# A hybrid eight-layer kernel: scan outputs formed transposed, C's norm spread by matmul, the head table inside the convolution, short stages merged

## The chip, the cores and the metric

One core of one Trainium2 chip runs the whole model as one program. The metric is the device time of one execution in microseconds (us). The engines are TensorE (PE in the profile; its weight loads are PEld), VectorE (DVE), ScalarE (ACT), GpSimd (POOL) and SyncE (SP), which mostly issues DMAs.

## The reference

The input x has 8 sequences of 256 tokens with 256 features. Eight layers follow each other, each as x = x + f(layernorm(x)):

```
x += attn_a(ln(x))     # 16 heads of 128, 64 slots; out = o_n * g * sigmoid(g) @ Wo.T
x += ffn(ln(x))        # ternary weights, groups of 64: w + (q*scale - w), q = clip(round(w/scale), -1, 1)
x += ssm(ln(x))        # L0_attn_b, below
x += ffn(ln(x))        # the same ternary weights again
x += small_attn(ln(x)) # one head of 256, adds its own normalised input too
x += moe(ln(x))        # 64 experts, 6 a token
x += gqa(ln(x))        # 16 heads in 4 groups; out = ctx @ w_dense.T
x += moe(ln(x))
```

The state-space layer has 24 heads of 64 features with 64 states:

```
x, z = split(rmsnorm(h) @ in_proj_w.T + in_proj_b);  x = silu(causal_conv4(x))
dt, B, C = split(x @ x_proj_w.T + x_proj_b);  B /= max(|B|, 1e-12);  C /= max(|C|, 1e-12)
a = exp(clip(A_log, -2.3, -0.01) * softplus(dt));  beta = 2 ** clip(log2_beta, -2, 2)
per step t: u_red = B*mean(x); surprise = mean(((1-a)*u_red)**2) / (ema + 1e-6)
  alpha = clip(base + (1-base)*relu(tanh(beta*surprise)), 0.01, 0.999)
  state = alpha*state + (1-alpha)*B x^T;   y = C . state
out = h + res_gate * ((y * silu(z)) @ out_proj_w.T + out_proj_b)
```

## The kernel before, in words

All activations stay in SBUF: `g.x` holds the 2048 tokens as 16 tiles of 128 tokens by 256 features, `g.xT` the normalised features of the stage, transposed. Each stage is a block of its own; a block ends when all its engines have ended, and within a block each engine has its order written out by hand, with semaphores between engines. There is no planner. An F32 matmul shows as two records; where precision has to be kept at the speed of F32R, an operand is split into a high and a low half (`high` = rounded to F32R by ACT, `low` = the rest by DVE) and three F32R products replace the F32 one (`PARTS`).

**Scan** (`scan_block`, L1393, once for each half of the sequences). A round is one pair of heads of one sequence (`m` or `n`, 256 tokens); 12 pairs times 4 sequences make 48 rounds in each half. The loop is pipelined: in a round TensorE projects B and C of the next round in 12 chunks of 6 F32R matmuls (`project_bc`, L1564) and puts between the chunks, in an order written out by hand, the small work: turn_y (L1629) of the round before, the squares for the norms (L1596), products C.B (L1603 and L1604), the output projection (L1635), z (`project_z`, L1577), the spread of alpha over columns (L1611), the outputs of two heads (L1620 to L1622), and the turn of x (L1587). The products use two tiles of 64 rows, one for each head. The outputs of a head are token rows by 64 columns: the decayed products `ad` are the stationary operand, x's 64 columns the moving one. DVE scales them by 1/|C| (L1795), multiplies by the gate of z (L1797), TensorE turns the result and ACT copies it (`yzT`, L1690) for the output projection. POOL takes the powers that make 1/|B| (L1530) and 1/|C| (L1536), and copies x for z (`copy_x`, L1516). Every fourth round begins a new pair of heads: its B and C weights are split anew, by ACT (L1681) and DVE (`split_low`, L1731), in three groups. SP loads the weights of the pair after.

**Before the scan** of each half come the convolution (`conv_block`, L1168: 12 chunks of 128 channels; TensorE L1208, ACT and DVE as a pipeline over chunks, `keep_low` L1280 last) and the head table (`surprise_block`, L1293: dt and the head means as sums over all 12 chunks by L1333, a turn, and a chain of DVE and ACT steps with exponentials and a logarithm). The scan's own weights and constants are loaded at its start.

**Ternary weights** (`ternary_block`, L856): once for gate_up (4 groups of 1024 columns), once for the projection (2 groups). DVE casts to bf16, ACT takes magnitude and sign, DVE the group means, the threshold and the scale, POOL multiplies by the sign (L924), DVE subtracts and adds, ACT copies, TensorE turns, ACT stores. `keep_block` then writes both to DRAM for the second feed-forward layer, in a block of its own.

**Norm** (`norm_block`, L172): before the state-space and small attention layers, whose residual is the normalised input, POOL also rewrites all 16 tiles of `g.x` (L265).

**Attention outputs.** The first attention (`attn_a_block`, 64 rounds) and the grouped one (`gqa`, 32 rounds) project their outputs with F32 matmuls (L593 and L2639). **End:** the last expert layer sums in quarters (L2486); a block of its own then stores the output.

## Time and profile before

| What | us |
|---|---|
| Median of 3 runs | 4585.17 (4583.56 to 4591.77) |
| The profiled execution | 4583.6 |
| Its span, first to last instruction | 4581.9 |
| TensorE, DVE busy | 3882.0 (85%), 2571.9 (56%) |
| ACT, POOL busy | 1480.3 (32%), 1083.6 (24%) |
| Mean granted TensorE clock | 0.934 |

The profile is of one execution. The busy share is an average over stages with different limits, so the rows below go by stretches of the span, counted in us from its start. Starts and durations are of records; matmuls are pipelined and their ends are modelled, so the distance between the starts of successive records tells more than their durations. "Idle before" is the time that the engine stood still just ahead of a group of instructions, and the name behind the arrow is what ended most of it.

### The profile page before, as it was taken

To read this page: it belongs to the slowest core of one execution; us is meant where nothing else is said; L and a number is where in the kernel's file an instruction comes from. 1 tells how busy PE (TensorE), PEld (TensorE's weight loads), DVE (VectorE), ACT (ScalarE), POOL (GpSimd) and SP (SyncE) were. 2 spreads that over 40 slices of the span, in tenths; PEclk is the share of its full clock that TensorE was granted. 3 is DMA by queue.
4 is the path that set the end of the run, shared out by engine and by line. 5 is a ranking of instruction groups with operands and counts; after the bars stand their busy time and mean duration, and the time that the engine had idled before them with its cause. 6 is when DMAs were issued, how large, how long until landed. Compare 5 with 4: busy or idle time off the path is not lost. (4 is left out here: it accounts for less than half of the span.)

```text
span 4581.9 us, 74011 instructions
## 1 busy us (share of the span) xinstructions
PE 3882.0 (85%) x26062; PEld 3363.6 (73%) x26062; DVE 2571.9 (56%) x5668; ACT 1480.3 (32%) x4473; POOL 1083.6 (24%) x1710
## 2 busy tenths in 40 slices
PE   7999999993765999999499999986768589998685
PEld 5888888882634999997299999965645378887353
DVE  6777777774764555555655555573363344444632
ACT  3444444442542222222422222243212144443121
POOL 1111111101021333332033333313017500000175
PEclk9999999996887999999799999988889899998898
DMA  1000000000001000000010000000149700001497
GB/s 59 11 9 9 9 10 9 8 1 28 28 14 44 33 32 32 32 32 22 23 46 32 32 32 32 32 28 10 55 129 257 173 20 1 1 1 51 130 254 173
DMA packets 148533, 221.79 MB, mean 48 GB/s; under 512 B 25977, under 2 KB 102457, under 8 KB 147530
## 3 DMA queue, kind: packets, MB, share of 16 engines
q1 hardware_dynamic: 123434, 177.86, 12.1%
q0 software_dynamic: 24864, 40.91, 4.8%
q8 instruction: 133, 2.18, 0.2%
q14 instruction: 102, 0.84, 0.1%
HBM read 182.22 MB, written 36.50 MB: 48 GB/s over the span
## 5 line engine op out<-in xcount | busy, mean ns | idle before, releaser
L1564 PE MATMUL ssm_pBC<-ssm_x_inner_high,ssm_w_bc_high 128*128 128x256 f32 x2304 | 701.6, 305 | 38.1 <-DVE ssm_w_bc_low L1731 38.1
L1564 PE MATMUL ssm_pBC<-ssm_x_inner_high,ssm_w_bc_low 128*128 128x256 f32 x2304 | 644.5, 280 | 0.0
L1564 PE MATMUL ssm_pBC<-ssm_x_inner_low,ssm_w_bc_high 128*128 128x256 f32 x2304 | 644.2, 280 | 0.0
L1564 PEld LDWEIGHTS ssm_pBC<-ssm_x_inner_high,ssm_w_bc_high 128*128 128x128 f32 x2304 | 435.7, 189 | 40.9 <-issue 38.3
L1564 PEld LDWEIGHTS ssm_pBC<-ssm_x_inner_low,ssm_w_bc_high 128*128 128x128 f32 x2304 | 436.9, 190 | 2.4
L1564 PEld LDWEIGHTS ssm_pBC<-ssm_x_inner_high,ssm_w_bc_low 128*128 128x128 f32 x2304 | 434.1, 188 | 0.0
L2350 POOL DMA_INDIRECT x_rows<-moe_exp_out,moe_token_of_slot x128 | 203.1, 1586 | 74.0 <-issue 37.6
L839 POOL TENSOR_TENSOR attn_a_oss_eps<-attn_a_oss,attn_a_eps_o 128x4 f32<-128x4 f32 x64 | 12.7, 198 | 872.2 <-ACT attn_a_sqo L750 872.2
L2341 POOL DMA_INDIRECT moe_exp_xe<-xn_rows,moe_token_of_slot x128 | 133.4, 1042 | 271.1 <-issue 148.0
L303 POOL TENSOR_TENSOR ssm_carrier<-all_ones 128x1 f32<-128x1 f32 x96 | 39.2, 409 | 659.2 <-PE ssm_pG L1587 659.2
L1705 ACT ACTIVATE ssm_BC<-ssm_pBC,ssm_bc_bias_now 128x256 f32<-128x256 f32 x96 | 45.4, 473 | 431.3 <-PE ssm_pBC L1564 431.3
L2378 PE MATMUL moe_exp_H<-moe_w,moe_exp_xeT 128*128 128x352 f32 x512 | 176.9, 469 | 1.1 <-issue 1.1
L1741 DVE COPY ssm_ssq<-ssm_pG 128x8 f32<-128x8 f32 x96 | 16.0, 166 | 283.0 <-PE ssm_pG L1596 283.0
L1746 DVE SCALAR_TENSOR_TENSOR all_x<-ssm_pY,ssm_res_gate,all_x 128x512 f32<-128x512 f32 x96 | 72.1, 751 | 152.4 <-PE ssm_pY L1635 152.4
L1530 POOL TENSOR_TENSOR ssm_inv<-ssm_ssq_bounded,ssm_minus_half 128x4 f32<-128x4 f32 x96 | 97.6, 1017 | 245.9 <-DVE ssm_ssq_bounded L1742 245.9
L776 ACT ACTIVATE attn_a_v<-attn_a_VG 128x256 f32<-128x256 f32 x128 | 49.1, 383 | 322.4 <-PE attn_a_VG L498 322.4
L2760 DVE TENSOR_REDUCE gqa_nmax<-gqa_M 128x1 f32<-128x128 f32 x128 | 37.3, 292 | 190.0 <-PE gqa_M L2617 190.0
L1208 PE MATMUL ssm_conv_ps<-all_xT,ssm_conv_w 128*128 128x512 f32 x192 | 93.8, 641 | 49.4 <-ACT ssm_conv_xp L1224 25.8
L2444 DVE SCALAR_TENSOR_TENSOR moe_exp_sg<-moe_exp_th,moe_exp_H 128x176 f32<-128x176 f32 x128 | 43.3, 338 | 161.5 <-ACT moe_exp_th L2420 161.5
L694 DVE TENSOR_TENSOR attn_a_og<-attn_a_on,attn_a_gs 128x512 f32<-128x512 f32 x64 | 44.3, 693 | 158.2 <-ACT attn_a_on L759 158.2
L2452 DVE TENSOR_SCALAR moe_exp_out<-moe_exp_Y,moe_exp_xe 128x256 f32<-128x256 f32 x128 | 61.9, 484 | 126.8 <-PE moe_exp_Y L2392 124.0
L1772 DVE TENSOR_TENSOR_SCAN ssm_decay<-ssm_pAL,ssm_start 128x256 f32<-128x256 f32 x192 | 130.8, 682 | 2.0 <-PE ssm_pAL L1611 2.0
(519 smaller groups left out, 11750.6 us busy)
## 6 DMA issues: line engine op xcount, KB each, us to landing
moe_w<-in_w13T SPq DMA_DIRECT2D x128, 352.0 KB, 4.1
ssm_w_bc<-in_xw_bc SPq DMA_DIRECT2D x78, 512.0 KB, 4.8
moe_w<-in_w2T SPq DMA_DIRECT2D x128, 192.0 KB, 4.9
attn_a_w_stage<-in_w_qkvg SPq DMA_DIRECT2D x56, 128.0 KB, 2.2
xn_rows<-moe_first_xn SPq DMA_DIRECT2D x2, 2560.0 KB, 9.6
x_rows<-moe_route_zero_rows SPq DMA_DIRECT2D x2, 2176.0 KB, 8.7
x_rows<-all_x SPq DMA_DIRECT2D x2, 2048.0 KB, 8.5
all_x<-x_rows SPq DMA_DIRECT2D x8, 512.0 KB, 7.0
```

What stands on the lines that cost most here:

```text
L694: V.tensor_tensor(og[:], on[:], gs[r % 4][:].rearrange("p t u d -> p u t d"), ALU.mult).then_inc(og_ready, 1)
L776: F(v[m % 3][:, t], VG[:, 0], ACT.Copy)
L1208: last = nc.tensor.matmul(ps[c % 2][t][:], w[c % RW][:, k, :], g.xT[:, k, at:at + NT], start=(k == 0), stop=(k == KD - 1))
L1530: G.tensor_tensor(inv[:, 0].rearrange("p t u -> p (t u)"), q8[:, 0].rearrange("p t u -> p (t u)"), small8[:, 0:4], ALU.pow).then_inc(inv_r ...
L1564: last = mm(pBC[q][:, h, :], ws[w_part][:, k, h, :], xm[x_part][:, k, ds((m % HB) * SEQ, SEQ)], start=(k + h + w_part + x_part == 0), stop ...
L1705: st.mark(F(BC[q][:, 0, :], pBC[q][:, 0, :], ACT.Identity, bias=bias[0]))
L1746: V.scalar_tensor_tensor(out=xt_, in0=pY[:].rearrange("p (t d) -> p t d", t=TPB), scalar=rg[:], in1=xt_, op0=ALU.mult, op1=ALU.add).then_i ...
L1772: st.mark(V.tensor_tensor_scan(d[:, 0:SEQ], pAL[:, u, :], start[:], 0.0, ALU.mult, ALU.add))
L2341: nc.gpsimd.indirect_dma_start(out=xe[e % GATHERED][:], out_offset=None, in_=xn_rows, in_offset=bass.IndirectOffsetOnAxis(ap=idx[:, e:e + ...
L2350: nc.gpsimd.indirect_dma_start(out=x_rows[e % SUMS], out_offset=bass.IndirectOffsetOnAxis(ap=idx[:, e:e + 1], axis=0), in_=out[e % OUTS][: ...
L2378: last = mm(H[e % 2][:], xeT[e % 2][:, k, :], w13[e % WEIGHTS][:, k, :], start=(k == 0), stop=(k == KD - 1))
L2452: V.tensor_scalar(out[e % OUTS][:], Yp[e % 2][:], xe[e % GATHERED][:, D + e:D + e + 1], 0.5, ALU.mult, ALU.mult).then_inc(y_kept, 1)
```

## The change

- Scan: z is formed as features by tokens (one matmul of 256 columns for each of two feature blocks, `wz_now` being POOL's copy of a pair's weights, made once for each pair); x needs no copy for it any more. The outputs become features by tokens: x's 64 columns are stationary, the decayed products moving, and head u writes the partitions 64u to 64u+63 of `pY`. Because tokens now lie along the columns, 1/|C| is spread by eight records of matmul into the other half of `pY` (`spread_norm`), DVE multiplies it by the gate (`gn`) and the outputs by that. No turn of y and no copy by ACT follow. `split_low` of a new pair's third group moves ahead of the squares' copy on DVE.
- Head table: its sums are added chunk by chunk in the convolution (`head_sums`, three chunks behind), into two PSUM tiles; exponentials and the rest are spread over the start of the scan block. The scan's weights are loaded during the convolution.
- Ternary: both matrices go through one pipeline of six groups with three load buffers; ACT casts, DVE multiplies by the sign, POOL does nothing. The store to DRAM goes from POOL's queue during the next norm.
- Norm with residual: POOL rewrites 6 tiles, DVE the other 10.
- Output projections of both attentions: three F32R products with split halves of weights and context.
- End: each quarter is stored as soon as it is summed.

The core of the diff:

```diff
                 def project_z():
-                    for t in range(TPB):
-                        for k in range(KD):
-                            last = mm(pZ[:, t, :], xc[q][:, k, t * P:(t + 1) * P],
-                                      wz[:, ds((m // HB) % 2, 1), k, :]..., start=(k == 0), stop=(k == KD - 1))
+                    pe.wait_ge(wz_ready, m // HB + 1)
+                    for k in range(KD):
+                        last = mm(pZ[:], wz_now[:, k, :], g.xT[:, k, ds(half * HT + (m % HB) * SEQ, SEQ)],
+                                  start=(k == 0), stop=(k == KD - 1))
-                def outputs(u):
-                    pe.wait_ge(ad_ready[u], n + 1)
-                    mm(y0, ad[u][:, 0, :], xt[p][:, 0, d], start=True, stop=True)
-                    mm(y1, ad[u][:, 1, :], xt[p][:, 0, d], start=True, stop=False)
-                    last = mm(y1, ad[u][:, 2, :], xt[p][:, 1, d], start=False, stop=True)
-                def turn_y():
-                    pe.wait_ge(yz_ready, n)
-                    for t in range(TPB):
-                        last = tr(pY[:, t * P:(t + 1) * P], yz[:, t, :], g.ident[:])
+                def spread_norm():
+                    pe.wait_ge(invc_ready, n + 1)
+                    wait(pe, x_added, n)
+                    for t in range(TPB):
+                        for u in range(2):
+                            last = mm(pY[u * DM:(u + 1) * DM, SEQ + t * P:SEQ + (t + 1) * P],
+                                      inv[:, 1, t, u:u + 1].to_broadcast([P, DM]), g.ident[:], start=True, stop=True)
+                def outputs():
+                    for u in range(2):
+                        pe.wait_ge(ad_ready[u], n + 1)
+                    pe.wait_ge(gn_ready, n + 1)
+                    for u in range(2):
+                        mm(pY[d, 0:SEQ], xt[p][:, 0, d], ad[u][:, 0:2, :], start=True, stop=False)
+                    for u in range(2):
+                        last = mm(pY[d, P:SEQ], xt[p][:, 1, d], ad[u][:, 2, :], start=False, stop=True)
-                part(range(0, 2)); turn_y(); part(range(2, 3))
+                part(range(0, 3))
                 squares(); products(0); products(1) ...
                 project_z(); spread_alpha()
+                spread_norm()
-                part(range(6, 10)); outputs(0); part(range(10, 11)); outputs(1)
+                part(range(6, 11)); outputs()
                 part(range(11, 12)); turn_x()
...
         # DVE, a round
+                if fresh:
+                    split_low(m // HB, 2)
                 ... copies of the squares, the residual add ...
-                if fresh:
-                    split_low(m // HB, 2)
                 ... alpha, z, the scans and ad of both heads ...
+                    V.tensor_tensor(gn[:], pY[:, SEQ:2 * SEQ], gz[p][:], ALU.mult).then_inc(gn_ready, 1)
                 ... the gate of the next round ...
-                    st.done(V.tensor_tensor(yv, pY[:, 0:SEQ]..., inv[:, 1]..., ALU.mult))
-                    V.tensor_tensor(yz[:], yz[:], gz[p][:], ALU.mult).then_inc(yz_ready, 1)
+                    V.tensor_tensor(yzT[:], pY[:, 0:SEQ], gn[:], ALU.mult).then_inc(yz_ready, 1)
...
         # convolution, TensorE
+            def head_sums(c):
+                pe.wait_ge(low_done, c + 1)
+                for i in two:
+                    for w_part, x_part in ((0, 0), (0, 1), (1, 0)):
+                        last = nc.tensor.matmul(pt[i][:], wts[w_part][:, c, :], xm[x_part][:, c, i * NT:(i + 1) * NT], ...)
+            for c in range(CM + 3):
+                if c < CM:
+                    project(c)
+                if c >= 3:
+                    head_sums(c - 3)
```

## Rows read from the trace of the kernel before

**Rows 1.** Windows by stage: window, length, busy (records) by engine, clock, DMA.

```profile
1074.95:1160.50 85.55, 11.81 (x48) 9.41 (x48) 39.51 (x54) 24.49 (x24) 15.59 (x6) 0.51 0.21 74
1278.60:1313.50 34.90, 6.76 (x32) 4.64 (x32) 13.47 (x48) 8.46 (x32) 29.00 (x31) 0.64 0.00 1
1313.50:1399.70 86.20, 46.55 (x96) 18.82 (x96) 72.97 (x62) 53.23 (x60) 0.12 (x2) 0.84 0.08 19
1399.70:1448.54 48.84, 20.31 (x80) 10.36 (x81) 11.21 (x30) 8.25 (x12) 4.03 (x11) 0.67 0.23 64
1448.54:2160.60 712.06, 693.50 (x5760) 674.99 (x5760) 382.61 (x949) 171.19 (x421) 233.29 (x523) 0.99 0.09 31
3656.00:4191.00 535.00, 507.26 (x3264) 448.02 (x3264) 252.30 (x826) 228.92 (x772) 19.30 (x21) 0.98 0.03 11
4573.58:4581.90 8.32, 0.00 (x0) 0.00 (x0) 0.00 (x0) 0.00 (x0) 0.00 (x0) 0.50 0.76 252
```

**Rows 2.** Timeline of TensorE, one scan round: start, length, line, records.

```profile
2692.53 1.05 PE L1577 MATMUL ssm_pZ<-ssm_w_z,ssm_xc 128*128 x8
2693.42 0.60 PE L1611 MATMUL ssm_pAL<-all_ident,ssm_alpha 128*128 128x128 f32 x4
2693.78 0.36 PE L1564 MATMUL ssm_pBC<-ssm_x_inner_high,ssm_w_bc_high 128*128 128x256 f32 x1
2693.98 0.28 PE L1564 MATMUL ssm_pBC<-ssm_x_inner_low,ssm_w_bc_high 128*128 128x256 f32 x1
...
2696.69 0.33 PE L1620 MATMUL ssm_pY<-ssm_xt,ssm_ad 128*128 128x64 f32 x2
...
2697.27 0.36 PE L1564 MATMUL ssm_pBC<-ssm_x_inner_high,ssm_w_bc_high 128*128 128x256 f32 x1
...
2701.03 0.38 PE L1629 MATMUL ssm_pY<-all_ident,ssm_yz 128*128 128x128 f32 x2
...
2702.83 0.71 PE L1603 MATMUL ssm_pA<-ssm_BC 64*128 64x256 f32 x4
2703.37 0.39 PE L1604 MATMUL ssm_pA<-ssm_BC 64*128 64x128 f32 x4
2703.69 1.13 PE L1635 MATMUL ssm_pY<-ssm_w_out,ssm_yzT 128*128 x4
2704.47 0.47 PE L1564 MATMUL ssm_pBC<-ssm_x_inner_high,ssm_w_bc_high 128*128 128x256 f32 x1
```

**Rows 3.** One scan by line (two groups); DVE's and POOL's timelines, pair's first round.

```profile
L1564 PEld LDWEIGHTS ssm_pBC<-ssm_x_inner_high,ssm_w_bc_low 128*128 128x128 f32 x1152 | 216.8, 188 | 0.0
...
L1611 PE MATMUL ssm_pAL<-all_ident,ssm_alpha 128*128 128x128 f32 x192 | 29.5, 276 | 12.9 <-DVE ssm_alpha L1757 12.9
...
2705.53 1.22 DVE L1731 TENSOR_TENSOR ssm_w_bc_low<-ssm_w_bc,ssm_w_bc_high 128x1024 fp32r<-128x1024 f32 x1
...
2703.56 1.02 POOL L1530 TENSOR_TENSOR ssm_inv<-ssm_ssq_bounded,ssm_minus_half 128x4 f32<-128x4 f32 x1 [1.85 <-DVE ssm_ssq_bounded L1742]
...
2705.52 2.08 POOL L1536 TENSOR_TENSOR ssm_inv<-ssm_ssq_bounded,ssm_minus_half 128x4 f32<-128x4 f32 x1
```

**Rows 4.** Quantisation by line: count, busy us, mean ns, idle before.

```profile
L952 DVE TENSOR_TENSOR L_ffn_quant_gu_hat<-L_ffn_quant_gu_magnitude,L_ffn_quant_gu_thr 128x1024 f32<-128x1024 f32 x4 | 4.9, 1225 | 0.1
...
L936 DVE CAST L_ffn_quant_gu_wb<-L_ffn_quant_gu_w 128x1024 bf16<-128x1024 f32 x4 | 2.8, 688 | 6.4 <-DMA L_ffn_quant_gu_w<-in_L_ffn_w_gate_up 6.4
```

**Rows 5.** Residual norm ahead of the state-space layer, by line.

```profile
L265 POOL TENSOR_SCALAR all_x<-all_x,ssm_norm_work 128x256 f32<-128x256 f32 x16 | 19.6, 1234 | 0.1
```

**Rows 6.** Timeline of the head table, all engines.

```profile
1407.58 0.76 DVE L1367 TENSOR_TENSOR ssm_tab_w_low<-ssm_tab_w,ssm_tab_w_high 128x576 fp32r<-128x576 f32 x1
...
1428.05 0.68 ACT L1346 ACTIVATE ssm_tab_dmT<-ssm_tab_ps,ssm_tab_b 48x512 f32<-48x512 f32 x1 [7.56 <-PE ssm_tab_ps L1333]
...
1428.78 0.69 PE L1338 MATMUL ssm_tab_T<-all_ident,ssm_tab_dmT 48*128 48x48 f32 x8 [0.77 <-ACT ssm_tab_dmT L1346]
```

**Rows 7.** Grouped attention by line, TensorE.

```profile
L2639 PE MATMUL gqa_Y<-gqa_w_dense,gqa_cT 128*128 128x256 f32 x512 | 121.1, 379 | 0.0
```

More of the change, by code:

```diff
@@ L720, in step @@
                     mask_w2()
+                if late and (n - 1) % BATCH == 0:
+                    split_wo((n - 1) // BATCH)
                 if front:
@@ L804, in step @@
                     keep_ogT()
+                if late and (n - 1) % BATCH == 0:
+                    split_wo((n - 1) // BATCH)
                 if front:
@@ L887, in _ @@
             def _(sp):
[L888 to L892 removed]
+                for r, (source, u, _) in enumerate(whole):
+                    wait(sp, cast, r - 2)
+                    sp.dma_start(w32[r % 3][:].rearrange("p (u n) -> p u n", u=u), source).then_inc(loaded[r % 3], 16)
             @block.scalar
@@ L914, in _, with keep @@
-                for i in two:
-                    wait(act, stored[i], (groups + 1 - i) // 2)
-            @block.gpsimd
-            def _(pool):
-                for r in range(groups):
-                    i, c = r % 2, r // 2
-                    pool.wait_ge(hat_ready[i], c + 1)
-                    pool.wait_ge(abs_ready[i], 2 * c + 2)
-                    nc.gpsimd.tensor_tensor(hat[i][:], hat[i][:], sign[i][:], ALU.mult).then_inc(signed[i], 1)
+                def keep(r):
+                    _, u, to = whole[r]
+                    act.wait_ge(turned, r + 1)
+                    F(to, ps[r % 2][:].rearrange("p (u k n) -> p u k n", u=u, n=P), ACT.Copy).then_inc(stored, 1)
@@ new lines, in start @@
+                def start(r):
+                    i = r % 2
+                    act.wait_ge(loaded[r % 3], (r // 3 + 1) * 16)
+                    wait(act, quantised, r - 1)
+                    F(wb[i][:], w32[r % 3][:], ACT.Copy).then_inc(cast, 1)
+                    act.wait_ge(cast, r + 1)
+                    wait(act, hat_ready, r - 1)
+                    F(pos[i][:], wb[i][:], ACT.Abs).then_inc(abs_ready, 1)
+                    F(sign[i][:], wb[i][:], ACT.Sign).then_inc(sign_ready, 1)
@@ L926, in _ @@
+                start(0)
+                for r in range(groups):
+                    if r + 1 < groups:
+                        start(r + 1)
+                    act.wait_ge(quantised, r + 1)
+                    wait(act, turned, r - 1)
+                    F(w_out[r % 2][:], wq[r % 2][:], ACT.Copy).then_inc(out_ready, 1)
+                    if r >= 1:
+                        keep(r - 1)
+                keep(groups - 1)
+                act.wait_ge(stored, groups)
             @block.vector
@@ L1041, in project @@
                     last.then_inc(y_half, 1)
-                if reloaded is not None:
-                    pe.wait_ge(reloaded, 32)
+                if again:
+                    pe.wait_ge(moved, 32)
                 for i in range(STEPS + CH + LATE):
@@ L1170, in conv_block @@
+def conv_block(nc, g, a, s, xm, half, tab, weights):
     two = range(2)
@@ L1186, in conv_block @@
     dve_steps = s.sem("dve_steps")
+    M2 = 2 * HM
+    hv, coef, ab = tab.values, tab.coef, tab.ab
+    wt = s.sb("w_tab", [P, CM, M2])
+    wts = [s.sb(f"w_tab_{n}", [P, CM, M2], F32R) for n in ("high", "low")]
+    bt = s.sb("b_tab", [M2, 1])
+    dmT = s.sb("dmT", [M2, HT])
+    pt = [s.ps(f"pt{i}", [M2, NT]) for i in two]
+    T = s.ps("T", [P, HTILES, M2])
+    tab_loaded, zeroed, wt_high, wt_low, clamped, exps, tab_out, tab_kept, turned, dm_kept = (s.sem(n) for n in (
+        "tab_loaded", "zeroed", "w_tab_high", "w_tab_low", "clamped", "exps", "tab_out", "tab_kept", "turned", "dm_kept"))
     with nc.Block() as block:
@@ L1642, in part @@
                             project_bc(k)
-                part(range(0, 2))
-                if tail:
-                    turn_y()
-                part(range(2, 3))
+                part(range(0, 3))
                 if back:
@@ L1996, with moe_layer @@
 SUMS = 2
-def moe_layer(nc, g, a, layer, dram):
+def moe_layer(nc, g, a, layer, dram, out=None):
     xn_rows, x_rows = dram
@@ L2460, in _, with sum_block @@
                         gated(e - 1)
-def sum_block(nc, g, layer, x_rows):
+def sum_block(nc, g, layer, x_rows, out=None):
     QT = TILES // 4
```

644 lines of the change are left out of this document (328 added, 316 removed).

## The prediction

> **What bounds the kernel now.** I read the windows by stage first [rows 1]. The scan (712 us in each half of the sequence, twice) has TensorE busy for 97% of its time at a granted clock of 0.99, DVE for 54%: it is the bound there, so what the change adds to or takes from TensorE's queue in a round counts in full, 96 times. The other stages that the change touches are bound otherwise. In the weight quantisation TensorE is busy 12 of 85.6 us and DVE 39.5: a chain of handovers. In the stage between convolution and first scan matmul (48.8 us) nothing is busy half the time: loads, the head table and loads again, in a row. In the residual norm POOL is busy 29 of 34.9 us. In the convolution DVE is (73 of 86 us), and TensorE has room. In the grouped attention TensorE is again (507 of 535 us), DVE less than half. The last window is a store alone. So after the windows come the TensorE timeline of one scan round [rows 2] and, for each short stage, the row of what ends last in it.
>
> **The scan round, which decides.** z, as eight records of 128 columns, takes 0.89 us (2692.53 to 2693.42); as four of 256 columns it streams the same, so nothing. Spreading alpha takes 0.36, and the next F32R record needs 0.20 where an ordinary one needs 0.118 (23 of them between 2693.98 and 2696.69): a return from plain F32 costs 0.08. An `outputs` of six records takes 0.58 (2696.69 to 2697.27), with its return 0.66, and there are two: 1.32. turn_y, two transposes at 2701.03 between two F32R records, takes about 0.21 with its return, and goes.
>
> The new outputs are two tiles of 64 columns, each with two records of 256 and two of 128 moving columns. The trace holds no such column tiles side by side. The nearest rows are the products, which have just this number of records and columns, in two tiles of 64 rows: 0.86 (2702.83 to 2703.69). At 0.111 for 128 columns and 0.22 for 256 they would be 1.32 one after another, 0.66 two at a time; I read that as two at a time with 0.2 for entering and leaving the tiled array. By that row the new outputs are 0.86 + 0.08 = 0.94: -0.38. spread_norm is eight records of 128 columns, new: pairwise 0.44, plus 0.2, plus a return that alpha's group used to pay, in all +0.73 with alpha's own last record drained. Sum per round: 0.73 - 0.38 - 0.21 = +0.14, times 96 = **+13 us**. Bounds: side by side with no entry cost, -0.28 a round, -27; strictly one after another, 1.38 for outputs and 0.96 for the norm, +0.81 a round, +78; that with entry costs, +118. I take the products' row because these are the same records.
>
> By the Trainium skill (TensorE: Matmul & The Clock Gate, "Part 3: Packing small matmuls") three column tiles gave 2.38 times one, close to row tiles; scaled to two that is some 1.6, an estimate, and the outputs would be near 0.82, which agrees with the products' 0.86; no run here shows it for columns.
>
> Are the operands there in time? gn needs the norm from TensorE, which is 3.5 us (five chunks of six records at 0.118) ahead of the outputs, and both of them now wait for the last decayed factor of the second head and for gn, one DVE pass later, where the first head's went ahead. TensorE reaches them about when gn is written. I put this at nothing, with up to 0.3 a round (+29) if gn is late. yz's turn, ACT's copy and POOL's copy of x go from ACT, PE and POOL: the copy of the weights (once in four rounds) replaces the last. None of those ends a round.
>
> In the first round of each new pair TensorE waits for alpha: 12.9 us in one half, in 11 rounds and the entry [rows 3]. The rows beneath show why: split_low's 1.22 us on DVE and, begun at the same moment, POOL's second power taking 2.08 instead of 1.02 as the first. Moving split_low ahead of the sums puts it before POOL's powers: the sums come 0.6 later, POOL is not held for 1.06. Net -0.4, 22 times: **-9** (bounds: 0 and -22). The tail of each half loses a turn, a copy and a DVE pass: **-3** for both.
>
> **Head table in the convolution.** From the end of the convolution to the first scan matmul, 48.8 us, twice [rows 1]. What stays of it at that place: the last chunk's six sums (1.4), ACT's copy (0.68), eight turns (0.69) [rows 6] and a DVE copy (estimated at 0.6), a block boundary (estimated at 1), then ACT's split (about 1.1) and DVE's (1.22, [rows 3]) of the first third of the weights, 6.7 in all, with a lower clock and handovers 8.6; the exponentials move beside the first round's 72 projections, whose 8.5 us hide them. In the convolution DVE, its bound, gets the difference of w_tab (0.76, [rows 6]), its copy (estimated at 0.5), small ones, and waits a little on ACT: +2.4; TensorE gets six records of 512 columns a chunk, 1.4 us at 0.118 for 256; it idles 39.7 of 86.2 us, 3.3 in each of 12 chunks, but the sums wait on DVE's low half, and the next projection is queued behind them: +2. So -48.8 + 8.6 + 4.4 - 1.0 (loads no longer at the entry) = -36.8 a half, **-73.6**. Bounds: -84 with all of it hidden; -50, if the clock that is granted in the convolution (0.84 now) falls and TensorE's 3.9 (46.6 over 12) and 1.4 us a chunk become longer than DVE's 6.1 (73 over 12).
>
> **Quantisation as one pipeline.** Per group DVE has a reduction, a threshold, two products, the difference and the sum, and takes the sign product from POOL (2.6 there): with 1.22 for each full pass, 0.69 for a pass that writes bf16, as the cast [rows 4], and 0.5 estimated for the small ones, 1.22 + 0.5 + 4 x 1.22 + 0.69 = 7.3, with handovers 7.5, times six = 45. In front of it 6.4 for the first load [rows 4] and two ACT passes; behind it a copy, eight turns, a copy and a boundary, 5. Together 58.5 for 85.6: **-27**. The store of the weights goes to POOL's queue, beside norm and feed-forward, and is waited for at their end: nothing. Bounds: -35 (three buffers hide the ends) and -15 (ACT, with five passes of 1.05 a group, out of order with DVE).
>
> **Residual norms.** POOL's sixteen updates of 1.23 us [rows 5] are the end of the norm of this stage and of another like it; six stay (7.4), ten go to DVE, whose 48 instructions of the stage take 13.5 us in all, 0.3 each [rows 1], behind its own work. The end is then that of DVE and ACT, about 8 earlier than the norm's end less a little: -11.5 and -12, **-23.5** (bounds -10, if POOL is held by DVE and each of its passes takes 2, and -25).
>
> **F32R output projections.** Grouped attention: sixteen F32 records of 256 columns a round (512 in 32 rounds, [rows 7]) become 24 F32R ones, 16 x 0.215 = 3.44 against 24 x 0.118 = 2.83 [rows 2], -0.6 in each of 32 rounds; DVE's four new passes fit its idle half, the split of weights in the first four rounds costs 3: **-15** (bounds -19 and 0). The first attention has 8 such records in each of 64 rounds: -0.3, at most -20; but there the chain over DVE's normalisation has hardly any slack, and DVE gets a pass more a round and a split in eight rounds: **-4** (bounds -20 and +6).
>
> **End.** Four stores, of which three run beside the last loads: of 8.3 us [rows 1] **-5.5** (bounds -3 and -6.5).
>
> **Sum.** The profiled execution took 4583.6 (span 4581.9, 1.7 around it). +13 -9 -3 -73.6 -27 -23.5 -15 -4 -5.5 = -147.6: 4436.0 by that execution; the median shown is 1.6 above it, so 4437.6. I forecast **4438 us**.
>
> **Rivals.**
> *Column tiles one after another.* For it: no row shows them in pairs, and a tile of 64 columns shares all its rows with the other. Against it: the products do run in pairs. The scan term is +78 instead of +13, or +118 with entry costs: 4503 to 4543.
> *Weight loads exposed: slower than before.* A record in a column tile could find the loading of its 64 weight columns not hidden behind the matmul before, because both use all the rows. The rows that bear on it: TensorE's loads take 0.19 at 128 columns [rows 3] and in the present queue are hidden, even at the distance of 0.11 that z's records have [rows 2]. Sixteen of the records a round are concerned; each paying 0.19 in a strict row adds 3.04 to +0.81, 96 x 3.85 = +370: 4795. It decides from 1.7 us a round (161 us of gains elsewhere over 96); at 0.1 for each pair the time is only some 80 later, 4518. The Trainium skill says on the page and in the part named above that weight loads overlap running matmuls only where the row groups differ; column tiles don't differ in them, and by that rule this rival would be the forecast. Against the rule speaks that matmuls of the full array, which all share their rows, have hidden loads throughout this round.
> *The clock of the convolution falls* or the first head sums hold its projections: the table's gain is -50 and not -73.6, and with gn late by 0.3 a round, 4490.
> *Tiles free of entry costs:* 4398.
> *The change doesn't do what it says* in the scan only: the outputs wait for gn in every round, which is the +29 above, 4467.
>
> **How the numbers follow.** The forecast's case has 0.56 (own range 4415 to 4468, the gn wait inside it); no entry costs 0.10; one after another 0.19; the convolution's clock 0.10; exposed loads 0.05. The range 4390 to 4525 leaves out part of the first rival's upper half, the exposed loads and a little below. A change under 0.2% (9 us), about what a measurement of this kernel can't tell from none, needs about +150 beyond the sum: 0.02; slower 0.04; faster 0.94.
>
> **What would show it.** In the changed trace: the two tiles' output records starting in pairs, two almost at once, and about 0.9 from the first to the next F32R record; a scan round near 14.4; first rounds of a pair with a TensorE wait of 0.6; from the last low half of the convolution to the first scan matmul under 10 us; quantisation near 58; the residual norm's last update on POOL no longer its end. Wrong it would be first by records of the column tiles in single file.

## The result, and the profile after

The changed kernel takes 4458.4 us (median of 4 runs, 4456.2 to 4461.1) where the kernel before took 4585.4 beside it (4583.6 to 4591.8): ratio 0.972, interval 0.970 to 0.974. 126.6 us of span went, 4581.9 to 4455.3; the forecast's sum was 147.6. The time lies 20 above the forecast of 4438, inside the forecast case's own range of 4415 to 4468.

Read by stage first. These are the windows of the changed kernel: window, length, busy us and records of TensorE, its weight loads, DVE, ACT and POOL, granted clock, DMA share, GB/s. In order: quantisation, residual norm, convolution with the table, what stays between it and the first scan matmul, one scan, grouped attention, the end.

```profile
1077.70:1133.40 55.70, 11.81 (x48) 9.41 (x48) 42.95 (x54) 29.72 (x30) 0.00 (x0) 0.50 0.18 57
1251.90:1275.00 23.10, 7.05 (x32) 4.90 (x32) 17.67 (x58) 8.47 (x32) 17.23 (x21) 0.62 0.00 1
1275.00:1374.70 99.70, 74.14 (x176) 32.24 (x176) 75.68 (x72) 55.71 (x64) 0.16 (x3) 0.81 0.16 40
1374.70:1378.90 4.20, 0.01 (x1) 0.04 (x1) 2.55 (x5) 2.95 (x4) 2.88 (x7) 0.50 0.00 0
1378.90:2097.40 718.50, 708.90 (x5664) 644.28 (x5664) 366.40 (x965) 158.68 (x377) 185.36 (x440) 0.99 0.09 31
3551.30:4071.60 520.30, 490.06 (x3520) 445.12 (x3520) 306.99 (x958) 233.28 (x776) 19.21 (x21) 0.97 0.03 11
4450.00:4455.30 5.30, 0.00 (x0) 0.00 (x0) 0.00 (x0) 0.00 (x0) 0.00 (x0) 0.50 0.71 251
```

Held against the kernel before, and, for stages that stand twice, with the second one added. Here a stage runs from its first to its last instruction, where the windows of [rows 1] and above lie a little beside them: the grouped attention is 535.4 and 519.0 us, and the end, counted from the end of the last sum, 9.7 and 5.3.

| stage | measured change, us | forecast |
|---|---|---|
| first attention | +2.7 | -4 |
| quantisation | -29.8 | -27 |
| residual norms (two) | -11.8 and -15.7 | -23.5 |
| convolution and table, up to the scan (two) | -31.1 and -31.3 | -73.6 |
| scan (two halves) | +12.3 | +1 (13 - 9 - 3) |
| grouped attention | -16.4 | -15 |
| end, behind the last sum | -4.4 | -5.5 |
| all other stages | -1.1 | 0 |

Three lines are short by 29.2 together: the scan by 11.3, the table by 11.2, the first attention by 6.7. The rest is 8.2 better than forecast.

**A scan round.** The timeline of TensorE in the changed kernel, from the products of one round to the outputs of the next (start, length, line, output from inputs, records):

```profile
1628.20 0.71 PE L1631 MATMUL ssm_pA<-ssm_BC 64*128 64x256 f32 x4
...
1629.06 1.13 PE L1666 MATMUL ssm_pY<-ssm_w_out,ssm_yzT 128*128 x4
1629.84 0.47 PE L1595 MATMUL ssm_pBC<-ssm_x_inner_high,ssm_w_bc_high 128*128 128x256 f32 x1
1630.14 0.29 PE L1595 MATMUL ssm_pBC<-ssm_x_inner_low,ssm_w_bc_high 128*128 128x256 f32 x1
...
1632.06 0.29 PE L1595 MATMUL ssm_pBC<-ssm_x_inner_high,ssm_w_bc_low 128*128 128x256 f32 x1
1632.18 1.03 PE L1606 MATMUL ssm_pZ<-all_xT,ssm_w_z_now 128*128 128x256 f32 x4
1633.05 0.60 PE L1639 MATMUL ssm_pAL<-all_ident,ssm_alpha 128*128 128x128 f32 x4
1633.58 0.66 PE L1647 MATMUL ssm_pY<-all_ident,ssm_inv 128*64 128x128 f32 x8
1634.17 0.39 PE L1595 MATMUL ssm_pBC<-ssm_x_inner_high,ssm_w_bc_high 128*128 128x256 f32 x1
...
1637.70 0.28 PE L1595 MATMUL ssm_pBC<-ssm_x_inner_high,ssm_w_bc_low 128*128 128x256 f32 x1
1637.91 0.65 PE L1657 MATMUL ssm_pY<-ssm_ad,ssm_xt 128*64 128x256 f32 x4
1638.40 0.39 PE L1660 MATMUL ssm_pY<-ssm_ad,ssm_xt 128*64 128x128 f32 x4
1638.71 0.39 PE L1595 MATMUL ssm_pBC<-ssm_x_inner_high,ssm_w_bc_high 128*128 128x256 f32 x1
```

The column tiles run in pairs: eight norm records take 0.59 to the next F32R record (1633.58 to 1634.17), the four of 256 columns and four of 128 of the outputs 0.80 (1637.91 to 1638.71), where a strict row would need 0.96 and 1.38. Ungrouped, the two records of a pair start 7 ns apart. But look at the record ahead of the tiles. From 1637.70, the last F32R record, to 1637.91 is 0.21 where 0.118 is usual, and alpha's four transposes take 0.53 to the norm's first record (1633.05 to 1633.58) where they took 0.36 to the next F32R record [rows 2]. The entry into the tiles is paid before their first record, the return after their last.

Ordinary rounds went from 14.24 to 14.58 us, first rounds of a pair from 15.47 to 14.99. An ordinary round, added up from start to start over nine rounds of either kernel: z -0.02; alpha and the norm +0.76; the two blocks of outputs 1.17 to 0.80, -0.36; turn_y -0.14; the 72 F32R records, which include all returns and the entry ahead of the outputs, 9.05 to 9.14, +0.09. Sum +0.33.

**What the other stages show.** Quantisation and norm by line (records, busy us, mean ns, idle before): POOL is gone from the first, and six updates are left to it in the second.

```profile
L977 DVE TENSOR_TENSOR L_ffn_quant_hat<-L_ffn_quant_hat,L_ffn_quant_sign 128x1024 f32<-128x1024 f32 x6 | 7.3, 1224 | 0.2
...
L275 POOL TENSOR_SCALAR all_x<-all_x,ssm_norm_work 128x256 f32<-128x256 f32 x6 | 7.8, 1311 | 0.1
...
L242 DVE TENSOR_SCALAR all_x<-all_x,ssm_norm_work 128x256 f32<-128x256 f32 x10 | 4.3, 500 | 0.0
```

The convolution, timelines of TensorE and DVE; in brackets the idle time before and what ended it:

```profile
1315.51 0.60 PE L1315 MATMUL ssm_conv_pt<-ssm_x_inner_high,ssm_conv_w_tab_high 128*48 128x512 f32 x1 [2.39 <-DVE ssm_x_inner_low L1407]
...
1324.23 3.92 DVE L1392 SCALAR_TENSOR_TENSOR ssm_conv_acc<-ssm_conv_xp,ssm_conv_conv_w,ssm_conv_acc 128x1024 f32<-128x1024 f32 x3 [1.36 <-ACT ssm_conv_acc L1347]
```

TensorE stands 2.4 us for DVE's low half ahead of the head sums; the next projection is queued behind them, ACT gets it late, and DVE, the stage's bound, stands 1.4 in turn. This comes in every second chunk: DVE's low halves follow each other at 6.1 and 7.6 us by turns, where they came every 6.1 before. The stand itself is not all of it. Windows of the six head sums behind such a stand, and of six in the kernel of the experiment further down, where TensorE stood only 1.09 us ahead of them:

```profile
1315.50:1318.04 2.54, 2.53 (x6) 1.29 (x7) 2.50 (x5) 1.41 (x2) 0.00 (x0) 0.52 0.03 6
```

```profile
1322.69:1324.10 1.41, 1.41 (x6) 0.84 (x7) 1.41 (x2) 0.29 (x1) 0.00 (x0) 1.00 0.31 87
```

Behind the 2.39 us of standing the granted clock is 0.52, nearly all at the lower of its two levels (1.2 GHz), and the six sums take 1.1 us longer than at 1.00 (2.4 GHz). That would be most of the 1.4 that DVE then stands. From the last low half to the first scan matmul it is 9.0 us.

**First rounds of a pair**, timelines of DVE, POOL and TensorE in the changed kernel:

```profile
1730.44 1.23 DVE L1752 TENSOR_TENSOR ssm_w_bc_low<-ssm_w_bc,ssm_w_bc_high 128x1024 fp32r<-128x1024 f32 x1 [2.14 <-ACT ssm_w_bc_high L1707]
...
1734.08 1.01 POOL L1569 TENSOR_TENSOR ssm_inv<-ssm_ssq_bounded,ssm_minus_half 128x4 f32<-128x4 f32 x1
...
1735.45 0.16 DVE L1795 TENSOR_TENSOR ssm_alpha_raw<-ssm_alpha_raw,ssm_alpha_base_now 128x4 f32<-128x4 f32 x1
...
1735.88 0.54 PE L1639 MATMUL ssm_pAL<-all_ident,ssm_alpha 128*128 128x128 f32 x3 [0.20 <-DVE ssm_alpha L1796]
```

POOL's second power takes 1.01, not the 2.08 of [rows 3], and TensorE waits 0.20 for alpha, not 1.01.

### The profile page after: what moved, and what is told of

It reads as the page before. It is cut to its first block and busy times, and to the rows that moved or that the text cites. A ratio compares the mean times of both kernels' runs of the same rounds, so it can differ in the third digit from the quotient of the medians.

```text
span 4455.3 us, 74570 instructions
## 1 busy us (share of the span) xinstructions
PE 3904.2 (88%) x26382; PEld 3295.8 (74%) x26382; DVE 2628.5 (59%) x5892; ACT 1464.0 (33%) x4395; POOL 948.1 (21%) x1514
## 5 line engine op out<-in xcount | busy, mean ns | idle before, releaser
L1735 ACT ACTIVATE ssm_BC<-ssm_pBC,ssm_bias_now 128x256 f32<-128x256 f32 x96 | 45.5, 474 | 461.7 <-PE ssm_pBC L1595 461.7
L313 POOL TENSOR_TENSOR ssm_carrier<-all_ones 128x1 f32<-128x1 f32 x96 | 24.7, 257 | 753.4 <-PE ssm_pG L1615 753.4
L1723 ACT ACTIVATE ssm_q<-ssm_q 128x4 f32<-128x4 f32 x96 | 19.8, 206 | 357.6 <-POOL ssm_q L1568 357.6
L2409 PE MATMUL moe_exp_X<-all_ident,moe_exp_xe 128*128 128x128 f32 x256 | 56.1, 302 | 90.8 <-DMA moe_exp_xe<-xn_rows,moe_token_of_slot 90.4
```

What stands on the lines that cost most here:

```text
L1735: st.mark(F(BC[q][:, 0, :], pBC[q][:, 0, :], ACT.Identity, bias=shift[0]))
L2409: last = tr(X[e % 2][:, k, :], xe[e % GATHERED][:, k * P:(k + 1) * P], g.ident[:])
```

## The experiments

Differences to the changed kernel's 4458.4 are taken from medians; spans and rounds are those of the profiled executions.

### The scan: what makes a round 0.33 longer

**Outputs as before, token by token, with turn_y and without the norm's spread** (z stays transposed):

```diff
-  spread_norm()
-  outputs()      # both heads, column tiles
+  outputs(0)     # after chunk 9, 128x64 blocks as in the kernel before
+  outputs(1)     # after chunk 10
+  turn_y()       # after chunk 1 of the next round
```

> The changed kernel with the outputs of the kernel before (tokens by features, full array) and the turn of y back; z stays transposed, 1/|C| is multiplied by DVE on the tokens, and the gate by DVE on the turned y, so ACT's copy of the turned y stays away; no spread of the norm. Theory 1, the records: the two visits to column tiles and the eight records of the norm cost more than the turn and the second output block that they replaced, so the ordinary scan round falls from 14.58 to 14.25 us, the time by 0.33 x 96 = 32 to 4426 us (4420 to 4434). Rival A: a third of the 0.33 is the F32R projection itself, whose records stand 0.1187 to 0.120 apart in the changed kernel and 0.1177 before, because its weights lie elsewhere in SBUF: then the round is 14.35 to 14.4 and the time 4436 to 4441. Rival B: DVE's gate pass at the head of the round makes the sums late and alpha with them: 14.58 or more, 4458 or more.

Measured: 4437.6 (4435.3 to 4439.9), ratio 0.968 (0.966 to 0.970), ordinary round 14.38. Undoing the outputs gives 0.20 a round, not the whole 0.33; rival A's 14.35 to 14.4 was right. So the transposed outputs, with the norm spread in tiles, are a loss of 21 us, and 0.13 a round has another source. TensorE's timeline shows it: in a stretch of plain projections, 16 steps from record to record,

```profile
1639.85 0.29 PE L1595 MATMUL ssm_pBC<-ssm_x_inner_low,ssm_w_bc_high 128*128 128x256 f32 x1
...
1641.77 0.29 PE L1595 MATMUL ssm_pBC<-ssm_x_inner_high,ssm_w_bc_low 128*128 128x256 f32 x1
```

an F32R record takes 0.120 though no column tile is left in the kernel. The mean of such steps over whole rounds is 0.1170 before, 0.1189 in the changed kernel and 0.1189 here: times 72 records, 0.13 to 0.14 a round.

**The norm spread over the full array**: ACT widens the factors, and two matmuls of 128 columns replace four in 64-column tiles.

```diff
-  for u in range(2):
-      mm(pY[u*DM:(u+1)*DM, SEQ+t*P:SEQ+(t+1)*P], inv[:, 1, t, u:u+1].to_broadcast([P, DM]), g.ident[:])
+  mm(pY[:, SEQ+t*P:SEQ+(t+1)*P], inv_wide[:, t, :], g.ident[:])
...
+  F(inv_wide, inv[:, 1] repeated DM times, ACT.Copy)
```

> The changed kernel, but ACT first writes 1/|C| over 64 columns for each head, and TensorE spreads it with two F32 matmuls of the full array (four records) in place of eight in column tiles; the outputs stay in column tiles. Theory 1: alpha, norm and the return take 1.12 + 0.22 us now; without entering and leaving the tiles the norm is 4 x 0.109 = 0.44 and follows alpha directly: round 14.58 - 0.27 = 14.31, time 4458 - 26 = 4432 us (4426 to 4440). Rival: ACT's copy (0.41, behind POOL's second power) comes after alpha and TensorE waits for it: no gain or a loss, 4455 to 4475.

Measured: 4429.4 (4427.0 to 4432.3), ratio 0.966 (0.964 to 0.968), round 14.29. The timeline of TensorE in this kernel:

```profile
1712.14 1.03 PE L1607 MATMUL ssm_pZ<-all_xT,ssm_w_z_now 128*128 128x256 f32 x4
1713.01 0.60 PE L1640 MATMUL ssm_pAL<-all_ident,ssm_alpha 128*128 128x128 f32 x4
1713.44 0.61 PE L1647 MATMUL ssm_pY<-all_ident,ssm_inv_wide 128*128 128x128 f32 x4
1713.81 0.37 PE L1596 MATMUL ssm_pBC<-ssm_x_inner_high,ssm_w_bc_high 128*128 128x256 f32 x1
```

Alpha to norm is 0.43 (was 0.53), norm to F32R 0.37 (was 0.59), with the same number of columns streamed per tile. What went is the visit to the tiles: 0.29 a round, 29 us by the time. With this, the transposed form is the faster one (4429 against 4438 with token outputs). The Trainium skill says that changing the tiling mode drains TensorE (TensorEngine Tiling (Array Packing), "Key Properties"); the trace agrees, and the 0.1 ahead of the first record and 0.2 from it to the return are what a visit costs here. A little of it seems to come back as a wait: the outputs now start 0.25 behind the last F32R record, not 0.21, and in every round 0.15 behind the end of DVE's `gn` (0.43 in the changed kernel). That speaks for a wait for `gn`; no run tests it.

**One head after another** in norm and outputs, to see whether the order in which the records are issued makes the pairs.

```diff
-  for t in range(TPB):
-      for u in range(2):    # norm; outputs: both heads' first blocks, then both second ones
+  for u in range(2):        # norm; outputs: head 0 whole, then head 1
+      for t in range(TPB):
```

> The changed kernel with the records of the column tiles issued head by head (all of tile 0, then all of tile 1) in norm and outputs; nothing else changed. Theory 1, tiles run two at a time only where neighbours in the queue are in different tiles: the norm's records go from 0.055 to 0.109 apart (+0.38), the outputs from 0.60 to 1.2 (+0.55): round 15.5, time 4458 + 90 = 4548 us (4530 to 4560), which is the rival of the prediction with entry costs (4543). Rival: TensorE takes records of a free tile ahead, so that the order of issue does not matter: round 14.58, 4458.

Measured: 4461.1 (4459.9 to 4463.8), ratio 0.973 (0.971 to 0.974), round 14.59: no single file. Its timeline of TensorE around the outputs:

```profile
1712.01 0.28 PE L1595 MATMUL ssm_pBC<-ssm_x_inner_high,ssm_w_bc_low 128*128 128x256 f32 x1
1712.22 0.66 PE L1657 MATMUL ssm_pY<-ssm_ad,ssm_xt 128*64 128x256 f32 x4
1712.70 0.39 PE L1658 MATMUL ssm_pY<-ssm_ad,ssm_xt 128*64 128x128 f32 x4
1713.03 0.39 PE L1595 MATMUL ssm_pBC<-ssm_x_inner_high,ssm_w_bc_high 128*128 128x256 f32 x1
```

In program order two records of L1657 and two of L1658 belong to head 0 and come first; the trace has all four of L1657, in pairs 13 ns apart, ahead of those of L1658. So, by the starts in the trace, records for one tile start ahead of earlier ones for the other. The rule of the Trainium skill that the prediction weighed (TensorE: Matmul & The Clock Gate, "Part 3: Packing small matmuls"), loads overlap only where the row groups differ, is not what this trace shows. The loads of the same stretch,

```profile
1712.22 0.20 PEld L1657 LDWEIGHTS ssm_pY<-ssm_ad,ssm_xt 128*64 128x64 f32 x4
```

are all four over by 1712.42, while the first pair of records, begun at 1712.22, still runs and the second pair has not begun (1712.49): tiles that share all rows overlap with loads.

### The slower F32R step: addresses

Two paddings in the memory of a partition, nothing else changed. The first aligns the projections' operands; the second moves the weights so that their distance to x's halves is what it was before (modulo 8192 bytes).

```diff
+  s.sb("pad_x", [P, 56]); s.sb("pad_w", [P, 32])     # first kernel
+  s.sb("pad_w", [P, 144])                            # second kernel
```

> The changed kernel with two unused tiles put ahead of x's halves and ahead of the scan's split weights, so that each of these four tiles begins at a multiple of 512 bytes in its partition (they begin at 288 and 160 past one now; before at 288 and 224); no instruction is changed. Theory A: the slower step of the F32R projection (0.1187 to 0.120 us a record against 0.1177 before) is where its operands lie: the step falls to 0.1177 or less, the round by 0.1 or more, the time to 4448 us or less (at 0.1133, the shortest step of the kernel before, 4420). Theory B: addresses have no part in it, round 14.58, 4458.

> The changed kernel with one unused tile of 576 bytes ahead of the scan's split weights, so that their distance to x's halves is again that of the kernel before, modulo 8192 bytes; no instruction is changed. The run with aligned operands showed that the steps of the F32R records change with addresses (a regular 0.120 in place of 0.113 to 0.123), if not for the better. Theory A, the distance between stationary and moving operand decides: the step goes back to 0.1177 and 0.1133, the ordinary round from 14.58 to 14.45, the time from 4459 to 4447 us (4442 to 4452). Theory B, it is something else of the round (what the other engines read meanwhile, how the program lies): step 0.1185 to 0.120, 4456 to 4462.

Measured: the first 4461.9 (4461.6 to 4463.9), ratio 0.973 (0.971 to 0.975); the second 4452.8 (4449.5 to 4456.9), ratio 0.972 (0.970 to 0.974). The windows of the first scan, from its first to its last projection, for the changed kernel,

```profile
1378.90:2081.60 702.70, 699.05 (x5620) 637.88 (x5620) 359.87 (x947) 157.25 (x375) 182.66 (x434) 1.00 0.09 32
```

for the aligned operands,

```profile
1381.40:2085.70 704.30, 700.70 (x5620) 639.58 (x5620) 359.96 (x947) 157.17 (x375) 182.49 (x434) 1.00 0.09 32
```

and for the old distance:

```profile
1378.20:2077.50 699.30, 694.87 (x5620) 633.62 (x5620) 359.86 (x947) 157.53 (x375) 183.40 (x434) 1.00 0.09 32
```

The same 5620 records take 3.4 us less or 1.6 more for nothing but addresses. A padding also moves every tile that is allocated behind it, so the runs show that places matter, and not which tile's. Alignment was the wrong idea. The old distance gives the step of 0.1177 and a round of 14.49 (14.45 expected), with a time 0.8 above the range of its theory: a step of 0.113, which the kernel before has in the two chunks behind turn_x, did not come back.

### First rounds of a pair

**The split of the weights' low part back to its old place**, after the sums:

```diff
-  if fresh: split_low(m // HB, 2)      # ahead of the sums
   ...
+  if fresh: split_low(m // HB, 2)      # behind the residual add, as before
```

> The changed kernel with DVE's split of a new pair's third weight group back behind the residual add, as before. Theory 1, as predicted: it then runs beside POOL's second power, which takes 2 us instead of 1, and alpha is late again: TensorE's wait in the first round of a pair goes from 0.2 to about 1.0 us, those rounds from 15.0 to 15.8; 22 x 0.8 = 18: 4477 us (4472 to 4480). Rival: what shortened the wait was that POOL's copy of x and its turn are gone, or that the spread of alpha comes later by the rest of the round: the wait stays at 0.2 to 0.4, 4458 to 4463.

**POOL's copy of x back** (its result is read by nothing):

```diff
+  G.tensor_copy(xc[:], g.xT[:, :, block])
```

> The changed kernel in which POOL again copies the 512 columns of x for each round, behind its copy of the biases; nobody reads the copy. Theory 1: in the kernel before, this copy ran beside DVE's second step of alpha, which took 0.61 us there and 0.16 in the changed kernel; that is 0.45 of the 0.81 us by which TensorE's wait in a pair's first round fell, the moved split the other 0.37. With the copy the wait goes from 0.2 to about 0.65 in 22 rounds, and ordinary rounds keep 14.58, because alpha is 0.6 early there: 4459 + 10 = 4469 us (4465 to 4472). Rival: the step on DVE was long for another reason (its operands' form), the wait stays at 0.2, 4457 to 4462.

Measured: 4464.0 (4462.2 to 4466.9), ratio 0.974 (0.973 to 0.976), with a wait of 0.56 in first rounds; and 4466.0 (4464.0 to 4470.4), ratio 0.974 (0.973 to 0.976), with 0.65. In the first of them, DVE and POOL:

```profile
1733.64 1.22 DVE L1752 TENSOR_TENSOR ssm_w_bc_low<-ssm_w_bc,ssm_w_bc_high 128x1024 fp32r<-128x1024 f32 x1
...
1733.74 1.99 POOL L1569 TENSOR_TENSOR ssm_inv<-ssm_ssq_bounded,ssm_minus_half 128x4 f32<-128x4 f32 x1
```

In the second, POOL and DVE:

```profile
1737.35 0.61 POOL L1580 COPY ssm_xc<-all_xT 128x512 f32<-128x512 f32 x1
...
1737.37 0.60 DVE L1800 TENSOR_TENSOR ssm_alpha_raw<-ssm_alpha_raw,ssm_alpha_base_now 128x4 f32<-128x4 f32 x1
```

The wait fell by 0.81 for two reasons of about the same size: 0.36 from the moved split, which holds POOL's power no longer, and 0.45 from the copy that is gone, beside which a DVE step of 4 columns took 0.60, not 0.16. The prediction had the first alone. The first run's expectation (a wait of 1.0, 4477) missed for this reason; the second, written with both parts in view, held.

### Convolution, first attention, norm

**Head sums one chunk later**, so that DVE has written the low half when TensorE comes to them:

```diff
-  for c in range(CM + 3): ...  if c >= 3: head_sums(c - 3)
+  for c in range(CM + 4): ...  if c >= 4: head_sums(c - 4)
```

> The changed kernel with the head sums in the convolution four chunks behind the projections instead of three. Theory 1: three behind, they make TensorE wait for DVE's low half (2.4 us in every second chunk, 8.2 at the first), the next projection comes late, and DVE, which bounds the stage, stands still 1.4 us in every second chunk: with four behind these waits of DVE go and the stage is 4 to 6 us shorter in each half, 4459 - 10 = 4449 us (4446 to 4452). Rival: DVE's extra time is its own (the splits of the table's weights and what follows them), and the wait only moves: 4456 to 4460; a longer tail at the end (one chunk more of sums, 1.4 us) would make it 4462.

Measured: 4441.0 (4440.6 to 4443.2), ratio 0.969 (0.968 to 0.971). Windows of its convolution, and DVE's timeline in it:

```profile
1272.40:1365.00 92.60, 69.51 (x176) 29.75 (x176) 75.34 (x72) 54.82 (x64) 0.18 (x3) 0.87 0.17 43
```

```profile
1309.03 1.22 DVE L1407 TENSOR_TENSOR ssm_x_inner_low<-ssm_conv_xg,ssm_x_inner_high 128x1024 fp32r<-128x1024 f32 x1
...
1315.31 1.22 DVE L1407 TENSOR_TENSOR ssm_x_inner_low<-ssm_conv_xg,ssm_x_inner_high 128x1024 fp32r<-128x1024 f32 x1
...
1321.42 1.22 DVE L1407 TENSOR_TENSOR ssm_x_inner_low<-ssm_conv_xg,ssm_x_inner_high 128x1024 fp32r<-128x1024 f32 x1
```

DVE is back at 6.1 to 6.3 us a chunk, at the same work (75.3 busy, 75.7 before the edit), and the stage is 7.1 shorter (99.7 to 92.6). The time fell by 17, more than expected. The two halves, up to the first scan matmul, account for 7.2 and 6.7 of it; most of the rest is the first attention, which ended 2.3 us earlier in this profile with the same code. The granted clock of the stage rose, 0.81 to 0.87. The run changes the wait and the clock behind it together, so it does not part the two.

**The first attention's output projection in plain F32 again:**

```diff
-  for i, j in PARTS: mm(Y, ogT[i], wos[j])     # three F32R products, operands split by ACT and DVE
+  mm(Y, ogT, wo)
```

> The changed kernel with the first attention's output projection in F32 again (8 records, no split of weights and context there); the grouped attention keeps F32R. Theory 1: its round is bound by the chain over DVE's normalisation, the 0.3 us that TensorE saves show as 0.08 a round, and the weight splits cost 0.5 in 8 rounds; undone, the attention ends 2 to 4 us earlier and the time is 4456 us (4453 to 4459). Rival: TensorE bounds it, and F32 costs 0.3 x 64 = 20: 4478.

Measured: 4457.6 (4452.6 to 4460.5), ratio 0.973 (0.971 to 0.975): the median can't tell it from the changed kernel. The profiled stage ends at 1073.5, not 1076.5, but in the ten kernels with this F32R code it ended anywhere from 1074.2 to 1079.1, and in the three with F32 (the one before, this one, the combined one below) at 1073.8, 1073.5 and 1075.5. By line, this kernel's projection and then one of the three products of the changed kernel's (records, busy us, mean ns, idle before):

```profile
L603 PE MATMUL attn_a_Y<-attn_a_w_out,attn_a_ogT 128*128 128x256 f32 x512 | 124.7, 387 | 1.4 <-ACT attn_a_ogT L781 1.4
```

```profile
L606 PE MATMUL attn_a_Y<-attn_a_w_out_high,attn_a_ogT_high 128*128 128x256 f32 x256 | 74.2, 290 | 2.8 <-DVE attn_a_ogT_low L713 2.8
```

Counted from start to start in a steady round, the projection shrinks from 1.72 to 1.43 us, as priced. But three other groups of the round grow by the same 0.29: `attn_a_VG` 1.50 to 1.63, `attn_a_O` 1.34 to 1.44, the turn of `attn_a_qv` 0.31 to 0.37. The list of waits shows what TensorE's weight loads for `attn_a_O` wait for, first in the changed kernel, then here (us in total, times, longest):

```profile
PEld attn_a_O L544 <- DVE attn_a_w L701: 28.5, 64, 1.4
```

```profile
PEld attn_a_O L543 <- DVE attn_a_w L697: 5.0, 3, 2.4
```

So the round takes back all that TensorE saves, a third of it (`attn_a_O`) in a wait for DVE that the list names. That the chain over DVE sets the other two groups as well is argued, not shown, and whether F32R costs anything beyond the 0.29, 0 to 3 us, these runs don't show.

**All residual-norm updates on POOL again** (so the ten go from DVE back to POOL):

```diff
-  POOL_TILES = 6
+  POOL_TILES = TILES
```

> The changed kernel with all sixteen tiles of the residual norms on POOL again (DVE rewrites none). Theory 1, POOL's row of passes ends these norms: the two stages are 11.5 and 12 us longer again, 4459 + 24 = 4482 us (4479 to 4486). Rival: the small attention behind the second norm does not wait for the rewritten x, or part of the gain came from elsewhere: 4470 to 4475.

Measured: 4482.1 (4481.1 to 4483.3), ratio 0.978 (0.976 to 0.979), 23.7 more. The windows show the stage of [rows 1] again, 34.9 with POOL busy 29.0:

```profile
1250.50:1285.40 34.90, 6.95 (x32) 4.88 (x32) 13.47 (x48) 8.46 (x32) 28.97 (x30) 0.58 0.00 0
```

### All that helped together

Four of the edits above in one kernel:

```diff
+  F(inv_wide, inv[:, 1] repeated DM times, ACT.Copy)     # the norm over the full array
+  for c in range(CM + 4): ...                            # head sums four chunks behind
+  mm(Y, ogT, wo)                                         # first attention in plain F32
+  s.sb("pad_w", [P, 144])                                # old distance of the weights
```

> The changed kernel with what the runs so far point to: the norm spread over the full array from ACT's wide copy, the head sums four chunks behind, the first attention's output projection in F32, and the old distance between the operands of the F32R projection. If the parts add up by their spans (-30 of e2, -14.4 of e6, -6.8 of e5, -3 of e8) it takes 4459 - 54 = 4405 us (4400 to 4412), ordinary round 14.20. Rival: the operands' distance no longer gives the short step, since the norm's wide tile and the program move other things: 4412 to 4416. Second rival: an earlier first sum or the longer program shifts the convolution's clock: 4420.

Measured: 4416.9 (median of its runs, 4409.1 to 4420.9), ratio 0.963 (0.962 to 0.965), faster than both kernels. Its convolution and its first scan in the windows:

```profile
1274.30:1366.80 92.50, 69.49 (x176) 29.91 (x176) 75.38 (x72) 54.81 (x64) 0.17 (x3) 0.87 0.16 43
...
1370.90:2072.20 701.30, 689.62 (x5472) 642.42 (x5472) 366.88 (x965) 177.44 (x425) 188.90 (x440) 0.99 0.09 32
```

A round is 14.17 (14.14 to 14.23). The profiled execution took 4409, four more than the expected 4405, and 47.9 less than that of the changed kernel, where 54 was expected. The first attention gave 1.0 of the 3 (it ended at 1075.5), the scans 33.9 of 36.8: the outputs start 0.28 behind the last F32R record where it was 0.25 in the full-array kernel, again 0.15 behind the end of `gn`, some 2.8 in 94 rounds. Neither rival is what shows: the step of an F32R record is 0.1173, and the convolution's clock 0.87. The median lies 8 above the profiled execution, and why this kernel's runs spread over 12 us stays open.

## Why the prediction was right, and where it was short

**The scan round** was read rightly in its parts. In the prediction's own terms (an entry and a return counted with the part that causes it): norm and alpha +0.73, measured +0.76; outputs -0.38, measured -0.34 (1.17 to 0.80, one return of 0.08 less, 0.1 for the entry); turn_y -0.21, measured -0.22. "Side by side, with entry costs", by the products' row, held. Column tiles one after another, the largest rival, and exposed weight loads are refuted: tiles run in pairs with their loads hidden, in both orders of issue that were run. Tiles free of entry costs is refuted too: the norm without its tiles saves 0.29 a round. The term that was missing is the step of an F32R record, taken as unchanged: from 0.1170 to 0.1189 at 72 records it makes +0.13 a round, 13 us in 96 rounds. The ordinary rounds as a whole miss by 0.19, 18 us: 13 by the step, the rest by small sizes of norm and outputs. That the scan's line is short by 11 alone is luck, as the first rounds gave 9 more than was asked of them. Addresses give 0.09 of the 0.13 back; the remaining part fits the chunks that ran at 0.113 before. The gn wait (rival at 4467, in the forecast's own range) did not come: the outputs start one entry after the last F32R record, and gn is ready 0.43 before them. It was near, though: with the norm's visit gone it seems to show, at 0.04 to 0.07 a round.

**First rounds** fell by 0.48 where the ordinary ones grew by 0.33: 0.8 each, not 0.4, 22 times, so some 18 for 9, by POOL's copy of x, which the prediction had hidden: "none of those ends a round" was wrong in first rounds, where it ran beside DVE's alpha. **The tails**, from the last spread of alpha to the end of a half, went from 12.0 and 11.2 to 11.3 and 10.0: -1.9, where -3 was forecast.

**The table** was the larger miss of one step: "the sums wait on DVE's low half, and the next projection is queued behind them: +2". The mechanism was named, the size was not: with TensorE's stand of 2.4 in every second chunk it cost 7.2 and 6.7 in the two halves beyond what is needed, as the sums a chunk later show. It came from holding TensorE's idle time (3.3 in a chunk) against 1.4 of work without asking at which point of the chunk the wait falls. The 8.6 left behind the convolution were right (9.0). The rival named both parts, a falling clock or sums that hold the projections, and its mechanism came half way: -62.4, between the forecast's -73.6 and its -50. The clock of the whole stage fell only a little (0.84 to 0.81), but it was low where it hurt, at 0.52 in the sums behind each stand, and they took 1.1 longer there, most of the 1.4 that DVE then stood. That the gain of the table came from moving its sums is read from the two traces; only the loss in it was tested.

**The first attention** was put at -4 and measured +2.7, inside its bounds. The 0.3 a round that TensorE saves came and was lost again in the same round, at least a third of it waiting for DVE: the prediction saw that DVE's chain has hardly any slack and still gave TensorE's gain the greater weight. The +2.7 is of two single executions, and the stage's end varies by more than that between kernels with the same code.

**The rest** came as worked out or a little better, but for the end: quantisation -29.8 for -27 (DVE's six sign products at 1.22, as priced), norms -27.5 for -23.5 (the second, with the small attention behind it, -15.7), grouped attention -16.4 for -15, end -4.4 for -5.5. The norms' part is shown by experiment; quantisation, grouped attention and the end are read from the two traces alone.

## What to carry to other kernels

Count the visits to a tiled form of the array, not only the columns: two small blocks side by side can cost more than one that fills the array, and an idle engine can widen the operand for it. A consumer that an in-order queue puts ahead of the next producer needs its operand a whole step earlier, so compare the time of each wait and not the idle sums; one more step of distance gave 14 us. A stand of TensorE can cost more than its length, when the clock is low behind it. Where an engine's chain already sets a stage, as DVE's in the first attention, a faster matmul that gives this engine more to do gains nothing.

## What was not expected of the hardware

- Entering the 64-column tiles costs about 0.1 us ahead of the first record, and the visit of the norm 0.29 in all, although the tiles then run at double rate.
- TensorE started records of one column tile ahead of earlier-issued ones of the other (13 ns apart in pairs, issued head by head).
- The step of an F32R record of 256 columns depends on where its operands lie: 0.1177 and 0.1189 on average in the scans of two kernels that differ by 144 floats of padding, 0.113 in some stretches. What of the addresses decides was not found.
- Behind a stand of 2.39 us six F32R head sums of 512 columns took 2.53 us at a granted clock of 0.52, behind one of 1.09 us they took 1.41 at 1.00.
- A DVE step of 4 columns takes 0.60 beside a POOL copy of 512 columns and 0.16 without it, and a POOL power of 4 columns 1.99 beside a DVE pass of 1024 columns and 1.01 without.
